# Two chained cross-attention layers: three PV products issued one slot later in TensorE's queue

### Which function is being tuned?

```python
# layer 0
out = attend(q, k_text, v_text) + attend(q, k_ip, v_ip)
x = out @ Wo.T + bo + x
# layer 1
text_out = softmax(q_h @ k_h * scale) @ v_h
scores = q_h @ ip_k_h * scale
text_probs = softmax(q @ k_text * scale)
sem = ((text_probs @ text) @ ip.T) * scale
ip_probs = softmax(scores + 0.5 * sem) * spatial_mask
out = (text_out + ip_probs @ ip_v_h) @ Wout + bout + x
```

### What was edited?

In TensorE's queue, the PV product of tile 0 moves from ahead of V tile 4 to behind score tile 3 and the turn of the last unit's output, the place that tile 1's had. The product of tile 1 moves behind V tile 5 and the side work that follows it (`text_ip`, `turn_semantic`). The product of tile 2 moves from between score tiles 4 and 5 to behind both. The V banks of three and two tiles were there before; no other engine's program changes.

```diff
                 score_tile(u, 2)
                 if ahead and g == 2:
                     logits(i + 1)
-                weigh(u, 0)
                 if more:
                     v_tile(n, 4)
                 score_tile(u, 3)
                 if u % STEPS:
                     o_turn(u - 1)
-                weigh(u, 1)
+                weigh(u, 0)
                 if more:
                     v_tile(n, 5)
                 elif l == 0:
...
                     text_ip(i + 1)
                 if ahead and g == 4:
                     turn_semantic(i + 1)
+                weigh(u, 1)
                 score_tile(u, 4)
+                score_tile(u, 5)
                 weigh(u, 2)
-                score_tile(u, 5)
                 if not more:
                     weigh(u, 3), weigh(u, 4), weigh(u, 5)
```

### What did one profiled run look like?

How to read it: one execution, slowest core, us unless ns; L and a number is a source line. 1 busy time by engine, 2 the same in 40 slices (tenths; PEclk the granted TensorE clock), 3 DMA queues, 4 the chain that set the end, 5 groups by cost and what they waited for, 6 DMA issues and landing times.

```text
span 1928.3 us, 53974 instructions
## 1 busy us (share of the span) xinstructions
PE 1833.7 (95%) x23163; PEld 1463.6 (76%) x23163; DVE 1164.6 (60%) x2904; ACT 781.8 (41%) x1569; POOL 430.7 (22%) x522
## 2 busy tenths in 40 slices
PE   7889999999999999998978999999999999999998
PEld 4567888888888788884556788878787877878874
DVE  5776666767676767546442556566565656565653
ACT  3243454455454545442221334344343433343441
POOL 3132342423242424221000112121121112121120
PEclk9999999999999999999999999999999999999999
DMA  5753344343344343443084122323131413232221
GB/s 242 150 169 84 117 136 123 124 129 116 111 127 120 105 143 97 132 146 136 13 153 140 26 54 83 91 69 106 48 106 41 126 48 104 58 112 55 82 54 43
DMA packets 122311, 198.49 MB, mean 103 GB/s; under 512 B 40424, under 2 KB 109432, under 8 KB 115480
## 3 DMA queue, kind: packets, MB, share of 16 engines
q1 hardware_dynamic: 116600, 164.50, 30.6%
q10 hardware_dynamic: 5472, 30.54, 4.4%
HBM read 133.91 MB, written 60.88 MB: 101 GB/s over the span
## 4 chain that ended last, share of the span: by engine, by line
PE 77%; DVE 8%; DMA 7%; ACT 4%; issue 2%; POOL 2%; SPq 0%; ACTq 0%; POOLq 0%; DVEq 0%
PE proj L510 50%; PE pv L658 5%; PE proj L477 5%; PE rows L611 4%; PE st L634 3%; PE rows L510 3%; DMA k_dram<-arena 3%; DMA arena<-k_dram 2%; PE st L642 2%; PE rows L612 2%; ACT arena L1005 1%; DMA cbuf<-w_dram 1%; DVE wparts L1344 1%; PE rows L620 1%; DVE w_hl L1366 1%
## 5 line engine op out<-in xcount | busy, mean ns | idle before, releaser
L510 PE MATMUL proj<-w_hl,cbuf 128*128 128x128 f16 x9600 | 602.0, 219 | 0.7 <-issue 0.7
L510 PE MATMUL proj<-cbuf,w_hl 128*128 128x322 f16 (+1 forms) x3840 | 595.1, 301 | 5.0 <-DVE arena L1507 2.6
L510 PEld LDWEIGHTS proj<-w_hl,cbuf 128*128 128x128 f16 x9600 | 549.2, 98 | 7.8 <-issue 1.3
L510 PEld LDWEIGHTS proj<-cbuf,w_hl 128*128 128x128 f16 x3840 | 369.7, 97 | 171.8 <-DVE arena L1507 2.9
L1257 POOL TENSOR_TENSOR arena<-arena 128x400 f16<-128x400 f32 x240 | 235.1, 979 | 937.3 <-ACT arena L1005 937.3
L1004 ACT ACTIVATE arena<-st,rs 128x400 f16<-128x400 f32 x480 | 287.0, 598 | 373.6 <-PE st L642 159.5
L1005 ACT ACTIVATE arena<-st,rs 128x400 f32<-128x400 f32 x480 | 285.6, 595 | 0.0
L980 ACT ACTIVATE arena<-proj 128x323 f16<-128x323 f32 (+1 forms) x160 | 70.5, 442 | 502.7 <-PE proj L510 489.0
L1552 DVE TENSOR_TENSOR arena<-arena 128x400 f16<-128x400 f32 x240 | 146.2, 609 | 139.7 <-ACT arena L1005 132.0
L658 PEld LDWEIGHTS pv<-arena 128*128 128x128 f16 x4480 | 184.6, 97 | 48.2 <-POOL arena L1257 13.2
L658 PE MATMUL pv<-arena 128*128 128x66 f16 (+1 forms) x4480 | 199.0, 185 | 11.7 <-POOL arena L1257 8.2
(11 more groups left out here) (166 smaller groups left out, 1793.8 us busy)
## 6 DMA issues: line engine op xcount, KB each, us to landing
arena<-k_dram SPq DMA_DIRECT2D x240, 185.2 KB, 3.6
k_dram<-arena SPq DMA_DIRECT2D x80, 322.5 KB, 2.9
c_dram<-cbuf SPq DMA_DIRECT2D x16, 1290.0 KB, 6.9
raw<-ctx_dram SPq DMA_DIRECT2D x14, 1290.0 KB, 7.7
cbuf<-c_dram SPq DMA_DIRECT2D x12, 1290.0 KB
cbuf<-w_dram ACTq DMA_DIRECT2D x24, 640.0 KB, 6.7
arena<-q_dram SPq DMA_DIRECT2D x48, 125.0 KB, 2.6
cbuf<-c_dram ACTq DMA_DIRECT2D x2, 2580.0 KB
```

Of the source, the lines that this page charges most:

```text
L510: mm = nc.tensor.matmul(out, x[a](k), w[b](k), start=(k == 0 and m == 0), stop=(k == KT - 1 and m == 2))
```

### What were the times without the change?

| | |
|---|---|
| time, median of 3 runs | 1921.87 us (1921.6 to 1924.43) |
| profiled execution | 1930.09 us, span 1928.3 us |
| PE busy | 1833.7 us (95%) |
| DVE busy | 1164.6 us (60%) |
| ACT busy | 781.8 us (41%) |
| POOL busy | 430.7 us (22%) |
| granted TensorE clock, mean | 0.991 |

### What happened to the run time?

Run time stayed within half a per cent, down by 0.42%.

| | before | after |
|---|---|---|
| time, median of 16 runs each | 1925.15 us (1921.6 to 1933.23) | 1918.14 us (1912.56 to 1922.69) |
| profiled execution | 1930.09 us, span 1928.3 us | 1914.11 us, span 1912.3 us |
| PE busy | 1833.7 us | 1827.4 us |
| granted TensorE clock, mean | 0.991 | 0.993 |

The ratio after to before is 0.9958, with a 95% interval of 0.9949 to 0.9967: 8.1 us faster (0.0042 x 1925.15), between 6.4 and 9.8 us; the two medians alone lie 7.0 us apart, which is inside that interval. The 16 runs of before have a median 3.3 us above that of the first three, so the gain is larger than the distance from 1921.87 to the new time. The two profiled executions lie 16 us apart, twice the gain; where the other half lies is told at the end.

The account below looks back on a forecast made before the run. TensorE was taken to bound the kernel (95% busy); 3.1 us in layer 1 and 1.8 us in layer 0 sum to 4.9 us off 1921.9, some 0.5 us perhaps given back: 1917.5 us, between 1914.0 and 1922.5.

Parts of the forecast that it names:

- TensorE bounds the kernel, and only its stops can pay: Whole kernel: TensorE busy 1833.7 of 1928.3 us (95%), same matmuls in another order, so only its few stops can pay.
- The nearest rival: Set up for the experiments: TensorE's work got cheaper, above all score tile 5 right behind 4; no chance given.
- layer 1's term: Waits for ScalarE's copy of the turned output: each window ends 0.44 - 0.22 = 0.22 us earlier, 14 times, 3.1 us.
- the forecast chain through exponential 4: Layer 1, semantic-turn windows: the 1.3 us stop for VectorE's maxima hangs on it; 0.22 us earlier, should give nothing back.
- layer 0's term: Tile 0's product waits some 0.24 us for VectorE's low part once per batch entry; gone, 7 x 0.25 = 1.8 us.
- The stops for GpSimd at tile 3's product: Layer 0: stops of 0.7 us, behind ScalarE's and GpSimd's context work, taken to stay as they are.
- the 0.5 us given back at score tile 5: Score tile 5, now right behind tile 4, just meets the end of exponential 3; some 0.5 us may go back.
- The strong case against: Score tile 5 or earlier output turn stops TensorE 0.1 us in 80 windows: 8 us against 4.9, 1925 us; slower 0.10.

Follow-up runs that it names:

- The four experiments: Against the kernel before: PV product of tile 0 moved alone, ratio 0.9956; tile 2's alone, 1.000; tile 0's only behind V tile 4, 0.9998; tile 1's alone, 1.0026.

### Why was the prediction right in direction and low in size?

**What made the kernel faster.** It is one of the three moves, that of tile 0's PV product from ahead of V tile 4 to behind score tile 3. Alone it took the kernel from 1924.2 to 1913.5 us (ratio 0.9956), no less than the whole change (0.9958, 8.1 us); by the lengths of the windows it is worth 10.9 us alone and the three moves together 7.8. The product had waited in TensorE's queue for VectorE's low part, and score tile 3, with a chain on ScalarE and GpSimd behind it, had waited in line behind the product. Both ends show in the windows' lengths: 0.67 us less in 7 windows of layer 0 and 0.22 us less in 14 of layer 1, 7.8 us in all; every other kind of window kept its length. The move of tile 1's product takes 3.1 us back, and that of tile 2's does nothing.

**Right: TensorE bounds the kernel, and only its stops can pay.** The order of the same matmuls made no window shorter in which there was no stop. The nearest rival was cheaper work by new neighbours, as TensorE's busy time fell by 6.3 us. With tile 2's product moved alone the busy time of the score tiles fell by 5.9 us, and the ratio was 1.000 [0.999, 1.0011]. The Trainium skill, Perfetto Trace Analysis, "Identifying the Most-Contended Engine", warns that matmul busy time is not a good measure of how close a kernel is to roofline, because pipelined matmuls look smaller in the trace. The trace agrees: here 5.9 us of busy time went without any gain in time.

**Right: layer 1's term.** It was forecast that ScalarE's copy of the turned output would come 0.44 us earlier and that the 0.22 us of tile 1's product, now behind the stop, would be lost again: 0.22 us in each of 14 windows, 3.1 us. The windows fell by 0.22 us each. Moved alone, tile 0's product brought 0.44 us in each of these windows, and tile 1's cost 0.22 us in each and made the kernel slower (1928.2 us against 1924.2, ratio 1.0026). The stop itself was read too small, 0.36 us where it was 0.52, which did not matter to a term that is 0.44 - 0.22. Where the window also hangs on VectorE's maxima, the stop for them grew from 1.3 to 1.5 us, yet the window still ended 0.22 us earlier, as the forecast chain through exponential 4 had it. In the kernel before that chain reads: exponentials of tile 4 at 1168.83 us, ScalarE's L1027 behind them at 1169.80, VectorE's L1634, which waits for it, at 1170.66, the maxima (L1528) behind it at 1172.44 and TensorE at 1173.32; after the change each begins 0.22 or 0.23 us earlier in its window.

**Mis-sized: layer 0's term, the step that failed.** The wait of tile 0's product for VectorE's low part was priced at 0.25 us in 7 windows, 1.8 us. These windows fell by 0.67 us each, 4.7 us in all, and the gap of 2.9 us is most of what the prediction lacked. Two things were missed:

- The idle time shown in front of the matmuls was taken for the stop. It counts from the modelled end of the matmul before (0.34 us for a score tile), while the next work can start 0.18 us after that tile's start. From start to start, tile 0's product came 0.60 us after score tile 2 where 0.18 would do: a stop of 0.42 us, with 0.26 shown. The weight load's row had shown 0.40. With the product moved only as far as ahead of score tile 3, the window fell by 0.43 us, to 17.90.
- The stops for GpSimd at tile 3's product were left as they were. That holds in the second unit of an entry, where the window kept 18.78 us. But in the third unit there was another one, of about 0.2 us, which no idle time in front of a matmul shows, only the 0.38 us in front of the weight load: nine matmuls took 1.45 us to the next start in place of 1.24. It hung on exponential 3, GpSimd's context work and GpSimd's low part, and so went when score tile 3 came earlier. There, and not in the second unit, ScalarE had idled for score tile 3 (0.58 us). With the half-way move, which leaves score tile 3 behind the product in the queue, the stop stayed.

**Wrong, but small: the 0.5 us given back at score tile 5.** After the change, no wait of a score tile for ScalarE shows between 250 and 845 us, and the layer 0 windows in which it was feared kept their length.

**The strong case against,** 0.1 us of new stops in each of 80 windows, did not come: the undisturbed windows without a stop are as long as before to 0.02 us.

**The time itself** is closer to the forecast (1918.1 against 1917.5 us) than the gain is (8.1 against 4.4 us): the kernel before measured 1925.2 us over 16 runs, where the forecast started from 1921.9 us over three. A start that was 3.3 us too low and a gain that was 3.7 us too small cancelled; that the forecast time came out within 0.6 us is luck.

### What carries over to other kernels?

In a queue that runs in order, put what feeds a chain on other engines ahead of work that may itself have to wait, and leave enough ready work ahead of the place where the chain's end is awaited; in layer 1's windows with a stop, one product moved the first way brought 0.44 us each, and another moved from before the stop to behind it cost 0.22. The earlier start pays only where the next engine would otherwise idle: in the second units of layer 0, where ScalarE was busy, it brought nothing. Measure moves one at a time: of the three here one carried the gain, one did nothing and one took part of it back. Price a stop of TensorE from start to start, against the same group where nothing stops it, and not by the idle time in front of its matmuls; the idle time in front of the weight load came to within 0.02 us of the stop in three of the four places measured here (0.40 for 0.42, 0.50 for 0.52, 0.28 for 0.29) and overstated it in the fourth (0.38 for 0.21). Where windows repeat, compare their lengths in the two traces one kind at a time: that resolved 0.22 us in a window, where the times of 5 to 24 runs gave only the sum, with 95% intervals 3.5 to 6 us wide.

### What did the runs show of the hardware that was not expected?

**Half of the distance between the two profiled executions is not the change's.** They lie 16.0 us apart. The windows account for 7.8. Another 4.2 us lie between the layers, where the stretch from the last turn of layer 0 to the first of layer 1 took 198.9 us before and 194.8 after. Nearly all of it is one wait of TensorE, before:

```profile
PE proj L510 <- DVE arena L1418: 9.4, 1, 9.4
```

and after:

```profile
PE proj L510 <- DVE arena L1418: 5.3, 1, 5.3
```

VectorE waits there for ScalarE, and ScalarE for the DMA that writes to k_dram (14.2 us idle before, 10.2 after). The four experiments took 194.5, 196.2, 195.6 and 199.0 us for the stretch, with 5.3 to 6.3 us for this wait. Each of them moves a product in one window of the stretch only, and a steady saving of 4.2 us there would bring the gain to 12.0 us, where its interval ends at 9.8. And 2.7 us lie in ten matmuls near the end, in the kernel before:

```profile
1901.49 6.31 PE L477 MATMUL proj<-qo,cbuf 128*128 128x400 f32 x10
```

and after:

```profile
1888.21 3.60 PE L477 MATMUL proj<-qo,cbuf 128*128 128x400 f32 x10
```

The busy time by stretch, of the kernel before (us; busy of PE, its weight loads, DVE, ACT, POOL; then the granted clock, the share of the DMA engines and GB/s):

```profile
1887.00:1901.00 14.00, 11.48 (x103) 7.21 (x103) 7.09 (x17) 6.35 (x13) 2.75 (x3) 0.97 0.08 30
1901.00:1908.00 7.00, 6.75 (x19) 3.52 (x19) 1.78 (x7) 0.08 (x1) 0.08 (x1) 0.57 0.09 30
```

The granted clock was 0.57 over these ten matmuls, most of the time at the lower of TensorE's two levels, 1.2 GHz; TensorE had several short stops just before, waiting for the last low parts of PV's tiles. After the change the same kinds of stops stood there, three of the five as long and the other two within 0.2 us, and the clock stayed at 1.00. With other orders the ten took 5.30, 5.30, 6.11 and 3.60 us. Each order was profiled once, so it is not shown whether the order has a part in it; but the whole change and the kernel with tile 1's product moved alone both took 3.60, and over 24 runs of the kernel before the mean granted clock varied from 0.990 to 0.996. One profile of each kernel must not be subtracted from another as a whole.

**The pitch of matmuls.** A V tile of 24 matmuls of 128 columns took 1.34 us from its start to the next work, 56 ns each, at a granted clock of 1.00, while the trace gives each a duration of 219 ns. The Trainium skill, TensorE: Matmul & The Clock Gate, "Wait — 56ns, not 53.3ns?", gives 55.6 ns from start to start at N = 128 once warm; the trace agrees.
